# Four products of constants between the two products of every scan token

**Trace summary.** The page is one execution under the profiler, slowest core; times in us unless marked ns, Lnnn a source line. Parts: engine busy times, 40 slices in busy tenths (PEclk is TensorE's granted clock), DMA queues, the critical chain, the costliest instruction groups (busy, mean ns, idle before and its releaser), DMA issues.

```text
span 3457.7 us, 85475 instructions
## 1 busy us (share of the span) xinstructions
PE 3194.3 (92%) x31138; PEld 2742.1 (79%) x31138; DVE 2244.9 (65%) x12089; ACT 1527.7 (44%) x3876; POOL 1523.0 (44%) x1872
## 2 busy tenths in 40 slices
PE   5789999999999999999999999999687999999998
PEld 4678878888887877888788788777566888888887
DVE  2577777777777777677777777776305666666664
ACT  1344444444444444444444444444232444444443
POOL 1344444444444444444444454444203555545453
PEclk7999999999999999999999999999757999999999
DMA  5000000000000000000000000000020000000000
GB/s 213 1 5 8 9 7 7 7 11 7 7 7 6 7 7 12 7 7 7 7 7 11 7 7 7 6 5 5 16 75 13 12 26 21 26 21 26 24 14 7
DMA packets 38534, 59.03 MB, mean 17 GB/s; under 512 B 4592, under 2 KB 36528, under 8 KB 37040
## 3 DMA queue, kind: packets, MB, share of 16 engines
q1 hardware_dynamic: 38128, 53.58, 4.7%
HBM read 44.12 MB, written 9.44 MB: 15 GB/s over the span
## 4 chain that ended last, share of the span: by engine, by line
PE 85%; ACT 7%; DVE 4%; issue 2%; POOL 1%; SPq 1%; DMA 0%; POOLq 0%; DVEq 0%; ACTq 0%
PE B L771 14%; PE B L829 12%; PE B L872 11%; PE B L883 10%; PE B L805 7%; PE B L841 7%; PE B L778 6%; PE B L862 4%; PE B L761 4%; PE B L849 3%; ACT score L1003 2%; PE B L964 2%; ACT xT L986 1%; PE B L855 1%; ACT w_sb L1036 1%
## 5 line engine op out<-in xcount | busy, mean ns | idle before, releaser
L696 POOL TENSOR_TENSOR score<-score,nmax 128x512 f32<-128x512 f32 (+1 forms) x1024 | 1009.1, 1001 | 738.5 <-DVE nmax L1151 737.5
L1003 ACT ACTIVATE score<-B 128x512 f32<-128x512 f32 (+1 forms) x1024 | 561.9, 572 | 571.9 <-PE B L829 569.7
L829 PE MATMUL B<-const_sb,score 128*128 128x128 f32 x3840 | 579.1, 280 | 57.8 <-POOL score L696 27.7
L690 POOL TENSOR_TENSOR rstd<-var,half 128x1 f32<-128x1 f32 x448 | 254.9, 570 | 844.6 <-DVE var L1242 844.0
L829 PEld LDWEIGHTS B<-const_sb,score 128*128 128x128 f32 x3840 | 451.9, 144 | 130.1 <-issue 41.7
L872 PE MATMUL B<-xT,w_sb 128*128 128x128 f32 x3328 | 438.3, 279 | 10.5 <-ACT xT L986 8.8
L771 PE MATMUL B<-xT,w_sb 128*128 128x128 f32 x3072 | 422.4, 285 | 24.7 <-ACT xT L986 14.0
L986 ACT ACTIVATE xT<-B,cols_sb 128x128 f32<-128x128 f32 x768 | 308.1, 459 | 291.4 <-PE B L761 289.0
L1151 DVE CUSTOM_DVE_ANT_0 score<-B,const_sb 128x128 f32<-128x128 f32 x1792 | 402.1, 285 | 49.0 <-PE B L805 28.0
L771 PEld LDWEIGHTS B<-xT,w_sb 128*128 128x128 f32 x3072 | 381.3, 196 | 60.2 <-issue 37.3
L872 PEld LDWEIGHTS B<-xT,w_sb 128*128 128x128 f32 x3328 | 405.1, 193 | 28.5 <-issue 13.2
(11 more groups left out here) (135 smaller groups left out, 4302.4 us busy)
## 6 DMA issues: line engine op xcount, KB each, us to landing
cs<-in_ctx_in_dram SPq DMA_DIRECT2D x64, 128.0 KB, 2.7
w_sb<-in_w_in_dram SPq DMA_DIRECT2D x1, 7168.0 KB, 22.8
w_sb<-in_w_in_dram SPq DMA_DIRECT2D x1, 4224.0 KB, 12.7
x<-in_x_dram SPq DMA_DIRECT2D x32, 128.0 KB, 2.1
x<-cn SPq DMA_DIRECT2D x32, 128.0 KB, 2.0
x<-x SPq DMA_DIRECT2D x32, 128.0 KB, 2.1
e<-mod SPq DMA_DIRECT2D x32, 128.0 KB, 3.4
out_dram<-cn SPq DMA_DIRECT2D x32, 128.0 KB, 2.0
```

Source lines behind the costliest of these rows:

```text
L696: pool.tensor_tensor(sc, sc, b["nmax"][:, s.g, 0:n].unsqueeze(2).to_broadcast([P, n, S]), ALU.subtract).then_inc(sub_ready[j], 1)
L829: mm = pe.transpose(out[:, h * S:(h + 1) * S], b["score"][:, s.g, h, :], ident)
L1003: act.activation(b["score"][:, s.g, 0:wide, :].rearrange("p h t -> p (h t)"), src[:, 0:wide * S], ACT.Exp, scale=-1.0).then_inc(free, 1)
```

**Timings so far.**

| what | value |
|---|---|
| median of three runs | 3457.85 us |
| the profiled execution's own time | 3459.49 us |
| its span in the trace | 3457.7 us |
| TensorE busy over the span | 3194.3 us (92%), 31138 products |
| ScalarE busy over the span | 1527.7 us (44%) |
| mean granted clock of TensorE | 0.96 of full |
| the scan's second products (line 964) | first start 2509.9 us, last 2600.9 us |
| line 964 in the chain that ended last | 2% of the span |

**Reference program.**

```python
# u: (64, 32, 128) inputs of the scan, A: (64, 64)
state[0] = u[..., 0]                       # column t of scan_sb holds u[t]
for t in range(1, 128):
    z = A @ state[t - 1]                   # 64x64 by 64x32, f32
    silu_t = z * sigmoid(z)
    state[t] = u[..., t] + silu_t
# then state @ Cmat goes back into the rows of x
```

**Change tried.** Between the first and the second product of each token 2 to 127, TensorE gets four bf16 products of `ones_bf` (128x128, all ones, set once at the start) with itself. They write bank 2, which nothing reads until the second phase starts it anew. They wait for nothing and signal nothing; in TensorE's queue they stand ahead of the wait for ScalarE. That is 504 more products in all.

```diff
             for t in range(2, S):
                 out = bank[t % 2][0:NS, 0:B]
                 pe.matmul(out, a_sb, scan_sb[0:NS, :, t - 1], start=True, stop=False)
+                for _ in range(4):
+                    pe.matmul(bank[2][:, 0:P], ones_bf[:, :], ones_bf[:, :], start=True, stop=True)
                 pe.wait_ge(scan_act, t - 1)
                 pe.matmul(out, a_sb, silu_sb[:, :, t - 1], start=False, stop=True).then_inc(scan_mm, 1)
```

**Forecast.** The prediction took the scan as bound by a TensorE-ScalarE chain at half clock. A raised clock gives 17.6 us, less about 1, plus 2 to 4 in the second phase: 3458 less 20, 3438 us, range 3424 to 3456.

**After the run.** The edit cost 1.5% of the run time.

The changed kernel takes 3507.61 us, the median of four runs (3504.83 to 3507.92), against 3457.09 us for the kernel before (also four); the ratio is 1.0147 with a 95% interval of 1.0129 to 1.0164. It is 50.5 us slower, and the forecast was 20 us faster.

What follows compares the result with a forecast made beforehand.

Steps and rivals of the forecast that it cites:

- The bound: Scan: a chain of TensorE and ScalarE taking 91 us, 0.73 us a token, at a granted clock of 0.50.
- The time to spare: TensorE's queue in the scan: four product instructions take 0.35 us per token, and the other 0.38 us are free.
- The columns of an added product: Scan: each added product streams 128 columns, about 0.107 us at 1.2 GHz and 0.053 at 2.4.
- The step that failed: Scan: the four added products occupy TensorE without a gap, and the clock rises within some microseconds of that.
- What the high clock gives back: Scan: awaited product from 0.42 to about 0.28 us, token to 0.59; 0.14 us times 126 is 17.6 us.
- its own factor of 0.61: Product of line 894: 444 ns at the low clock level and 273 at the high one.
- a faster start of the second phase: Start of the second phase, also at clock 0.50: the raised clock should give 2 to 4 us more.
- four products fit in at the high clock: Scan at 2.4 GHz: own products 0.18 us, added ones 0.21 to 0.38, together 0.39 to 0.56, within the shorter token.
- the 20 us of the forecast: Whole kernel: 3458 less 20, 3438 us; faster by over 0.3% with a chance of 0.74.
- The other side: Scan: clock not raised, added products delay the awaited one 0.1 to 0.3 us per token, about 3483 us; slower 0.13.

**Why the prediction was wrong.**

The kernel got 50.5 us slower where 20 us faster was forecast. The main cause: the four added products stand ahead of the awaited one in TensorE's queue, and at the low clock they do not fit into the wait for ScalarE. A token went from 0.727 to 1.107 us, which is 47.5 us over 125 steps, nearly all of the 50.5 us that the kernel lost. The granted clock stayed at 0.50 (1.2 GHz) in the whole scan.

- **The bound.** The forecast took the scan for a chain in which TensorE and ScalarE take turns at half clock, with time to spare on TensorE. That was right: the chain of waits before shows 0.43 us of product, 0.23 us of SiLU and a handover.

- **The time to spare was mis-sized.** The forecast read 0.085 us for each of the token's four product instructions, half of the 0.17 us from the start of the awaited product to the next product's weight load, and so 0.35 us of work and 0.38 us free. But that weight load starts while the awaited product still runs (at 2575.30 us, beside a product of 2575.14 to 2575.56), so its start does not give the pace of the queue. In the changed kernel, whose TensorE queue never idles, the first added weight load starts 0.56 us after the token's own work began, which leaves 0.17 us free. The window of the kernel before had a warning: TensorE was busy 26.18 of 30.00 us there, which is 0.09 us idle per token. With one added product per token in place of four a token took 0.787 us and the kernel 3465.9 us (1.0024 of the kernel before), so not even one fits at this clock.

- **The columns of an added product were priced right; a cost that comes once was put at nothing.** 0.107 us was forecast at 1.2 GHz, and 0.107 us is what each one cost between one and four per token. One product of 512 columns in place of four of 128 gave the same 138.4 us of scan: columns are paid for, and the weight loads behind the first are not. The Trainium skill, TensorE: Matmul & The Clock Gate, section Back-to-back issue gap, gives the columns divided by 1.2 GHz at the low clock, which these traces bear out. Beside the columns a token pays 0.12 us once, as soon as anything is added; the first added weight load, 0.10 us in the trace, is the likely part, which was not tried apart. So the 0.38 us that a token grew are 0.43 of columns and 0.12 once, less the 0.17 free. Only 0.05 of it follows from the forecast's own terms at the low clock.

- **The step that failed: that a fully occupied TensorE gets the high clock.** The forecast let the clock rise some microseconds after the added products closed the gaps. They closed them: TensorE was busy 138.72 of 138.80 us in the scan. The clock stayed at 0.50, and so it did with two products of 512 columns per token, that is 1024 columns. The Trainium skill, TensorE: Matmul & The Clock Gate, section Why this matters for your kernels, advises to keep TensorE continuously busy to get the full clock; here a scan that the profile calls busy without a gap did not get it, and the measurement decides. A burst of 24 bf16 products of 512 columns back to back, with the same all-ones operands, did raise it from 0.50 to 1.00 before the scan began.

- **What the high clock gives back was about right for a token.** The forecast had 0.28 us for the awaited product (its own factor of 0.61 would give 0.26) and 0.59 us for a token without added work on the chain. With that burst and no added products in the scan, while the clock was still at 1.00, they were 0.30 and 0.61 us. The 2 to 4 us that it added for a faster start of the second phase did not show: from the last awaited product to the end there were 854.9 us with the burst and four added products per token, where the clock was 1.00 as the second phase began, and 854.5 us in the changed kernel, where it was 0.50.

- **That four products fit in at the high clock was wrong too.** With the burst ahead of the scan, the four per token held the clock at 1.00, and the kernel took 3456.68 us, 0.9997 of the kernel before (0.9986 to 1.0007). The burst without added products in the scan gained nothing (3465.22 us, 1.0014), so it is at the low clock that the added products cost 50 us. But a token took 0.68 us and not 0.61, since TensorE's queue was full at that clock as well: the token's own work took 0.35 us of it where 0.18 was forecast, and the added products 0.33, within the forecast's 0.21 to 0.38. (With the burst and one added product per token, that product did fit: a token took 0.61 us while the clock was at 1.00.) Against 0.727 us before, the 0.68 us saves 5.6 us over the scan, and the burst costs about as much: from the end of the last product of the first phase to the first of the scan there are 8.2 us instead of 2.5. So even with the clock as hoped, the 20 us of the forecast were not there: had it risen without a burst, about 5.6 us would have been gained, an estimate from these token times.

- **The other side was named, and too small.** The forecast had 0.1 to 0.3 us more per token and 3483 us if the clock did not rise; it was 0.38 us, because the free time was 0.17 us and not 0.38, and because of the 0.12 us that come once.

What stays open is what about TensorE's activity decides on the clock: four added products per token hold it and do not raise it, and one does not hold it. These runs show the cases and not the rule. Two or three per token behind a burst, and a burst that ends when the loads land, were not tried. The second has a hurdle: with the burst, the load that the scan waits for was issued at 2509.3 us and took 1.8 us to land, and the granted clock was still 0.50 in the window up to 2513.0.

**What to carry to other kernels.**

Filler products on TensorE are free only while they fit into the wait at the clock that TensorE has, not at the clock they are meant to bring. Take the free time from a stretch in which the queue never idles, since pulled-ahead weight loads make a queue look shorter than it is, and count filler by its columns and by what the first one costs once. Raising the clock and holding it are two questions: try each by itself, look at the granted clock by window, and do not take a busy share of 100% as a sign that it will rise.

**What the runs showed of the hardware that was not expected.**

- TensorE was busy for 138.72 of 138.80 us and its granted clock was 0.50 throughout. With the same instructions per token, begun at 1.00 behind the burst, it was 1.00 throughout (85.50 of 85.50 us busy). The same loop has both clocks, and which one it had depended on the clock at which it started.
- Bf16 products put between f32 ones cost 0.12 us once beside their columns, with one added product as with four. The first weight load, 0.10 us long, is the likely reason, which no run shows by itself. The further loads were covered: four products with four loads cost as much as one product of the same 512 columns.
